# Token-major router scores, reordered routing, eight record buffers, and a first tile table filled by four sequences

**Profiler page.** The page is one execution under the profiler, slowest core; times in us unless marked ns, Lnnn a source line. Parts: engine busy times, 40 slices in busy tenths (PEclk is TensorE's granted clock), DMA queues, the critical chain, the costliest instruction groups (busy, mean ns, idle before and its releaser), DMA issues. The chain is left out here.

```text
span 1142.2 us, 26897 instructions
## 1 busy us (share of the span) xinstructions
PE 993.3 (87%) x6583; PEld 895.8 (78%) x6583; DVE 887.8 (78%) x2559; ACT 816.7 (72%) x2060; POOL 552.0 (48%) x841
## 2 busy tenths in 40 slices
PE   4449999999999999999999999999898467778870
PEld 4349999999999999999999999999544167767870
DVE  5738989898989898989898989898766445556655
ACT  2438888888888888888888888888645147656750
POOL 4224444444444445444544454445307737657674
PEclk9769999999999999999999999999989769989995
DMA  7274545454545454545455545543411286675636
GB/s 172 76 100 116 152 145 137 110 168 129 133 133 146 135 133 133 143 138 152 115 138 161 133 115 151 149 130 83 141 35 43 70 253 176 191 250 166 203 95 220
DMA packets 123269, 159.01 MB, mean 139 GB/s; under 512 B 21547, under 2 KB 76726, under 8 KB 123224
## 3 DMA queue, kind: packets, MB, share of 16 engines
q1 hardware_dynamic: 115416, 147.92, 46.8%
q0 software_dynamic: 4544, 8.47, 2.2%
q10 hardware_dynamic: 3264, 2.10, 0.7%
HBM read 48.89 MB, written 39.67 MB: 78 GB/s over the span
## 5 line engine op out<-in xcount | busy, mean ns | idle before, releaser
L627 POOL TENSOR_SCALAR probs<-probs,inv_sum 128x512 f32<-128x512 f32 (+3 forms) x512 | 268.0, 537 | 408.9 <-DVE inv_sum L750 408.9
L707 ACT ACTIVATE probs<-probs,neg_max 128x512 f32<-128x512 f32 (+3 forms) x512 | 285.2, 567 | 18.6 <-DVE neg_max L765 16.9
L765 DVE CUSTOM_DVE_ANT_0 probs<-ps_scores,mask 128x512 f32<-128x512 f32 (+3 forms) x512 | 238.2, 484 | 27.7 <-issue 13.5
L746 DVE TENSOR_TENSOR pt_lo<-ps_probsT,pt_hi 128x896 fp32r<-128x896 f32 (+1 forms) x256 | 207.8, 823 | 63.4 <-ACT pt_hi L686 59.9
L686 ACT ACTIVATE pt_hi<-ps_probsT 128x896 fp32r<-128x896 f32 (+1 forms) x256 | 166.7, 703 | 107.0 <-PE ps_probsT L861 107.0
L838 PE MATMUL ps_scores<-k_twice,q_both 128*128 128x256 f32 (+2 forms) x512 | 163.6, 330 | 15.3 <-issue 13.5
L92 PE MATMUL ps_out<-pt_hi,v_hi 128*128 128x256 f32 (+2 forms) x512 | 167.2, 327 | 2.3 <-DVE pt_lo L746 2.2
L93 PE MATMUL ps_out<-pt_lo,v_hi 128*128 128x256 f32 (+2 forms) x512 | 166.5, 325 | 0.0
L94 PE MATMUL ps_out<-pt_hi,v_lo 128*128 128x256 f32 (+2 forms) x512 | 166.5, 325 | 0.0
L861 PE MATMUL ps_probsT<-ident,probs 128*128 128x128 f32 x1280 | 160.8, 272 | 0.5 <-POOL probs L627 0.5
L839 PE MATMUL ps_scores<-k_pad,q_both 128*128 128x256 f32 (+2 forms) x512 | 161.2, 325 | 0.0
(11 more groups left out here) (203 smaller groups left out, 2249.5 us busy)
## 6 DMA issues: line engine op xcount, KB each, us to landing
k_twice<-k_hi SPq DMA_DIRECT2D x256, 128.0 KB, 2.3
hT<-split_weights SPq DMA_DIRECT2D x39, 512.0 KB, 3.8
slots<-empty_records SPq DMA_DIRECT2D x32, 520.0 KB, 3.2
w_in<-aw SPq DMA_DIRECT2D x64, 256.0 KB, 2.7
k_pad<-k_lo SPq DMA_DIRECT2D x128, 128.0 KB, 2.4
split_weights<-weight_split SPq DMA_DIRECT2D x32, 256.0 KB, 2.5
tile_in<-slots SPq DMA_DIRECT2D x39, 130.0 KB, 3.2
h_in<-hT SPq DMA_DIRECT2D x8, 512.0 KB, 2.9
```

Source lines behind the costliest of these rows:

```text
L627: nc.gpsimd.tensor_scalar(probs[u][:, at], probs[u][:, at], inv_sum[:, u, k:k + 1], 1.0, ALU.mult, ALU.mult).then_inc(normed, 1)
L707: nc.scalar.activation(probs[u][:, s_cols(qt)], probs[u][:, s_cols(qt)], ACT.Exp, bias=neg_max[:, u, k:k + 1], scale=-1.0, accum_out=row_s ...
L746: nc.vector.tensor_tensor(pt_lo[:, a:b], ps_pt[:, a:b], f32(pt_hi[:, a:b]), ALU.subtract).then_inc(pt_lo_done, 1)
L765: nc.vector.tensor_tensor_reduce(probs[u][:, s_cols(qt)], ps_s[k % 2][:, 0:WIDTH[qt]], mask[:, S - WIDTH[qt]:S], -SM_SCALE, HUGE, ALU.add, ...
```

**Starting point.**

| | before |
|---|---|
| median of 3 runs | 1143.24 us |
| profiled execution, its own time | 1143.93 us |
| its span in the trace | 1142.2 us |
| TensorE (PE) busy | 993.3 us (87%) |
| VectorE (DVE) busy | 887.8 us (78%) |
| ScalarE (ACT) busy | 816.7 us (72%) |
| GpSimd (POOL) busy | 552.0 us (48%) |
| mean granted TensorE clock | 0.947 of full speed |

**Computes.**

```python
# x: 8 x 512 x 128 (B, S, D); 16 heads of 64; 8 experts of width 512; TOP_K = 2
mod = (silu(c) @ wmod)                       # sa, ca, ga, sb, cb, gb; ga and gb kept away from 0
h = layernorm(x) * (1 + ca) + sa
x = x + ga * attention(h)                    # causal, W_K, W_Q, W_V, W_O
h = layernorm(x) * (1 + cb) + sb             # 4096 tokens
score = relu(h @ rw1 + rb1) @ rw2 + rb2      # 4096 x 8
gate  = softmax(score of the best two experts, -inf elsewhere)
out   = sum over e of gate[:, e] * (relu(h @ W1[e] + b1[e]) @ W2[e] + b2[e])
x = x + gb * out
```

**Modification.** It touches the preparation, the attention's start, and `mix_experts`:

- EARLY goes from 5 sequences to 4, so that the first table has 9 whole tiles instead of 13 and tile 0 waits for 32 scatters instead of 40; tile 9 waits for the other 32. POOL does 16 of the 32 early ones inside the routing loop, 4, 6 and 6 ahead of the last three `ln_rstd`. The later ones go four to each step of the tile loop.
- The router scores come out of TensorE with tokens on the partitions (16 small matmuls), so the step over `scoresT`, its transposes and its copy are gone. Slots are found one routing step earlier, `ln_rows` stands ahead of `find_slots`, and ScalarE's `gate_acc` and `exp_gap` come last in its step. The last group's position and slots move from the tile loop into the routing loop.
- Biases are kept in SBUF and copied from there for each tile, and not from a table in HBM that the attention's start wrote. The gates' rows are made by a transpose in the preparation.
- Eight buffers for records and biases instead of six. The store and the reload of x are in eight pieces, one per tile, instead of one each.
- At the end DVE adds the two answers, and not POOL.

```diff
-EARLY = 5
+EARLY = 4
 FULL_TILES = (CHOICES * EARLY * S - E * (TILE - 1) + TILE - 1) // TILE
@@ preparation
-                sp.dma_start(keep["rb2"][:], dram["rb2"].rearrange("(e a) -> e a", a=1)).then_inc(r_loaded, 16)
+                sp.dma_start(keep["rb2"][:], dram["rb2"].unsqueeze(0).to_broadcast([P, E])).then_inc(r_loaded, 16)
+            sp.wait_ge(gates_ready, 1)
+            sp.dma_start(dram["gate_rows"], gates[:]).then_inc(gates_stored, 16)
+            vec.wait_ge(gates_turned, 1)
+            nc.vector.tensor_copy(gates[:], bank[3][0:B, 0:D]).then_inc(gates_ready, 1)
-            pe.wait_ge(weights_lo, 3)
+            pe.wait_ge(weights_lo, 4)
+            pe.wait_ge(mod_step, 5)
+            nc.tensor.transpose(bank[3][0:B, 0:D], mod[:, GATE_B, :], ident[:]).then_inc(gates_turned, 1)
@@ attention, sync
-            with nc.allow_non_contiguous_dma("tables of biases and gates"):
-                sp.dma_start(dram["bias_rows"][:, :, 0:D], dram["b2"].unsqueeze(1).to_broadcast([E, P, D])).then_inc(tables, 16)
-                sp.dma_start(dram["bias_rows"][:, :, D:BIASES].rearrange("e p k -> p e k"), keep["b1"][:]).then_inc(tables, 16)
-                sp.dma_start(dram["gate_rows"].rearrange("b d -> d b"), keep["mod"][:, GATE_B, :]).then_inc(tables, 16)
@@ mix_experts, sync
-        IN, W1S, OUT = 6, 4, 4
+        IN, W1S, OUT = 8, 4, 4
+        PER_STEP = [4, 6, 6]
+            sp.dma_start(biases[:, :, 0:D], dram["b2"].unsqueeze(0).to_broadcast([P, E, D])).then_inc(bias_loaded, 16)
-                sp.dma_start(bias_in[i % IN][:], dram["bias_rows"][bass.ds(e, 1), :, :].rearrange("a p n -> p (a n)")).then_inc(tile_in[i % IN], 16)
+                sp.dma_start(bias_in[i % IN][:], biases[:, bass.ds(e, 1), :].rearrange("p a n -> p (a n)")).then_inc(tile_in[i % IN], 16)
-                if i == 2:
-                    sp.wait_ge(ln["rows"], B)
-                    sp.dma_start(dram["rows"].rearrange("(n p) d -> p n d", p=P), x[:]).then_inc(rows_stored, 16)
-                if i == FULL_TILES + IN:
-                    sp.wait_ge(rows_stored, 16)
-                    sp.dma_start(x[:]..., dram["rows"]...).then_inc(rows_loaded, 16)
+                if 1 <= i <= B:
+                    b = i - 1
+                    sp.wait_ge(ln["rows"], b + 1)
+                    sp.dma_start(dram["rows"][b * S:(b + 1) * S, :]..., x[:, tiles_of(b), :]).then_inc(rows_stored, 16)
+                if FULL_TILES < i <= FULL_TILES + B:
+                    b = i - FULL_TILES - 1
+                    sp.wait_ge(rows_stored, B * 16)
+                    sp.dma_start(x[:, tiles_of(b), :]..., dram["rows"][b * S:(b + 1) * S, :]...).then_inc(rows_loaded, 16)
@@ mix_experts, gpsimd
             for b in range(LAG, B):
-                if b == B - 1:
-                    scatter_sequence(0)
+                if b > LAG + 2:
+                    scatters(PER_STEP[b - LAG - 3])
                 ln_rstd(nc, pool, keep, ln, b, tiles_of(b))
-            for b in range(1, EARLY):
-                scatter_sequence(b)
+            scatters(CHOICES * EARLY * NT - sum(PER_STEP))
             for i in range(1, N + 3):
 ...
-                take = 2 * CHOICES if i < 3 else CHOICES
-                for b, t, k in late[:take]:
 ...
-            for b in range(B):
-                pool.wait_ge(back[b], CHOICES * 16)
-                nc.gpsimd.tensor_tensor(acc[:, b, :], acc[:, b, :], f32(hT[:, b, 0, :]), ALU.add).then_inc(both, 1)
+                scatters(4)
@@ mix_experts, scalar: the order in a step
-            copy_rows(b); gate_acc(s + 1); relu of b; exp_gap(group_ending(s - 4)); ln_modulate and ln_hi of s - 1
+            copy_rows(b); relu of b; ln_modulate and ln_hi of s - 1; gate_acc(s + 1); exp_gap(group_ending(s - 3))
@@ mix_experts, vector
-                nc.vector.tensor_scalar(scoresT[:], ps_score[0:E, :], keep["rb2"][:, 0:1], None, ALU.add).then_inc(scoreT_ready, 1)
-                nc.vector.tensor_copy(score[:, tiles_of(b), :], ps_scoreT[:, 0:NT * E]...).then_inc(score_ready, 1)
+                nc.vector.tensor_tensor(score[:, tiles_of(b), :], ps_score[:, 0:NT * E].rearrange("p (t e) -> p t e", t=NT),
+                                        keep["rb2"][:].unsqueeze(1).to_broadcast([P, NT, E]), ALU.add).then_inc(score_ready, 1)
             for s in range(LAG, B + LAG + 1):
+                g = group_ending(s - 3)
                 if s < B:
                     add_and_measure(nc, vec, keep, s, ps_turn[0][:])
+                    ln_rows(nc, vec, keep, ln, s, s)
+                if g is not None:
+                    find_slots(g)
                 if 0 <= s - 1 < B:
                     ln_split(vec, keep, ln, s - 1)
-                if b >= 0:
-                    copy_scores(b)
-                g = group_ending(s - 4)
-                if g is not None:
-                    find_slots(g)
-                if s < B:
-                    ln_rows(nc, vec, keep, ln, s, s)
+                if s - LAG < B:
+                    copy_scores(s - LAG)
                 if g == COUNTED[0]:
                     whole_tiles()
-                if b >= 0 and group_ending(b) is not None:
-                    pick(group_ending(b))
+                if group_ending(s - LAG) is not None:
+                    pick(group_ending(s - LAG))
             for i in range(N + 3):
                 if i == 2:
-                    find_slots(len(PICKS) - 1)
-                if i == 3:
                     other_tiles()
@@ at the end
+                    vec.wait_ge(back[b], CHOICES * 16)
+                    nc.vector.tensor_tensor(acc[:, b, :], acc[:, b, :], f32(hT[:, b, 0, :]), ALU.add).then_inc(both, 1)
@@ mix_experts, tensor
-                for f in range(FT):
-                    pe.wait_ge(rectified, b * FT + (f + 1))
-                    last = nc.tensor.matmul(ps_score[0:E, :], keep["rw2"][:, f, :], relu[b % 2][:, f, :], start=(f == 0),
-                                            stop=(f == FT - 1))
+                pe.wait_ge(rectified, b * FT + FT)
+                for t in range(NT):
+                    for f in range(FT):
+                        last = nc.tensor.matmul(ps_score[:, t * E:(t + 1) * E], relu[b % 2][:, f, t * P:(t + 1) * P], keep["rw2"][:, f, :],
+                                                start=(f == 0), stop=(f == FT - 1))
-                g = group_ending(s - 4)
-                if s >= LAG + 1:
-                    turn_scores(s - LAG - 1)
-                if g is not None:
-                    position(g)
+                if group_ending(s - 3) is not None:
+                    position(group_ending(s - 3))
-                if i == 1:
-                    position(len(PICKS) - 1)
```

More of the change, by code:

```diff
@@ L120, in build @@
             rw1=sb("rw1_split", [P, 2, F], F32R),
-            rw2=sb("rw2_sb", [P, FT, E]), rb1=sb("rb1_sb", [P, FT]), rb2=sb("rb2_sb", [E, 1]),
+            rw2=sb("rw2_sb", [P, FT, E]), rb1=sb("rb1_sb", [P, FT]), rb2=sb("rb2_sb", [P, E]),
             b1=sb("b1_sb", [P, E, FT]),
@@ L233, in prepare @@
         rw1_raw = sb("rw1_raw", [P, F])
[L234 removed]
+        sign, size, gates = sb("gate_sign", [P, 2, B]), sb("gate_size", [P, 2, B]), sb("gates", [B, D])
         bank = [part.enter_context(nc.psum_tensor(f"prep_bank{i}", [P, 512], F32)) for i in range(8)]
@@ L243, in prepare @@
         staged = sem("first_staged")
+        gates_turned, gates_ready, gates_stored = sem("gates_turned"), sem("gates_ready"), sem("gates_stored")
         emptied = sem("emptied")
@@ L508, in attention @@
         cleared = sem("cleared")
-        filled, tables = sem("slots_filled"), sem("tables_stored")
+        filled = sem("slots_filled")
         piece, piece_split = sb("weight_piece", [P, 2, P]), sb("weight_split", [P, 2, 2, P], F32R)
@@ L941, in mix_experts @@
         w2 = sb("w2_split", [P, E, FT, 2, D], F32R)
+        biases = sb("biases", [P, E, BIASES])
         gate_b = sb("gate_b_rows", [P, B, D])
@@ L953, in mix_experts @@
             relu = [routing(f"relu{q}", [P, FT, S]) for q in (1, 0)][::-1]
-            scoresT = routing("scoresT", [E, S])
         def over_sequence(b):
@@ L969, in mix_experts @@
         ps_turn = [pb(f"ps_turn{q}") for q in range(2)]
-        ps_score, ps_ln, ps_scoreT = ps_y[0], ps_y[1], ps_turn[1]
+        ps_score, ps_ln, ps_place = ps_y[0], ps_y[1], ps_turn[1]
         ln, added = keep["ln2"], keep["residual"]["added"]
         hidden, rectified = sem("hidden"), sem("rectified")
-        scored, scoreT_ready, score_turned, score_ready = (
-            sem(n) for n in ("scored2", "scoreT_ready", "score_turned", "score_ready"))
+        scored, score_ready = sem("scored2"), sem("score_ready")
         consts, step_done, gap_ready, exp_ready = (sem(n) for n in ("consts", "step_done", "gap_ready", "exp_ready"))
@@ L980, in mix_experts @@
         table_ready = sem("table_ready")
-        w2_loaded, gates_loaded = sem("w2_loaded"), sem("gates_loaded")
```

(92 more changed lines are left out.)

23 lines of the change are left out of this document (5 added, 18 removed).

**After the run.** The edit saved 3.3% of the run time.

The changed kernel takes 1105.22 us (median of 4 runs, 1102.92 to 1106.25) where the kernel before takes 1142.30 us (4 runs, 1141.02 to 1144.5): a ratio of 0.9671, with a 95% interval of 0.9647 to 0.9694. It is faster by about 37 us. The prediction said 1126 us and a range of 1112 to 1137 us: the direction was right, the size was not, by more than the range allowed.

A forecast was written before the change was run, and what follows sets the result against it. POOL was taken to set the pace behind the attention. Tile 38 loaded 11 us earlier, 3 to 4 us from buffers and 2 us at the end, less up to 1 us of waits, gave about 17 us less: 1126 us, range 1112 to 1137.

The forecast's parts named there:

- waits in the preparation: Before the attention: extra waits in the preparation were to cost up to 1 us.
- Eight buffers: Tile loop: eight buffers may take 3 to 4 us off the load of tile 38, forecast near 1084 us.
- the pace of the kernel before: Tile loop up to tile 38: 4.5 us per tile before; 29 tiles at 4.3 to 4.5 us make 125 to 130 us.
- Tile 9 near 957 us: Second table's first tile: waits for all 64 scatters and is loaded near 957 us; tile 13 was loaded at 983.02 us.
- Six steps of four scatters and two answers: Between first answer and tile 9's load: six such steps, at 1.27 us each scatter or answer, take 46 us.
- the first answer: Behind the attention: with x stored in pieces, the first answer goes out at 909 us, 28 us earlier.
- the forecast of 895 to 900 us: End of the routing loop: it must end before TensorE can start a tile, near 895 to 900 us.
- The store of x: At tile 0: storing the whole of x fills the DMA engines, so the first answer goes out only at 937.13 us.
- The routing loop: Behind the attention: the routing loop gives up its pass over scoresT; its steps were to shorten, no separate size given.
- four more tiles behind the gate: Tile loop after tile 9: four more tiles cost 17 to 18 us; tile 38 is still loaded 11 us earlier.
- The last stage: At the end: DVE operations of 1.67 us beside POOL's adds become shorter but more, 2 us less.
- The way to slower that the prediction named: Routing and tile loops: find_slots waits for ScalarE, scatters start late, 29 tiles run at 4.9 us: 1148 us; slower 0.05.

**Why the prediction was right in direction and 21 us off in size.**

The main cause of the measured outcome is that three waits went: one of TensorE at the attention's start, behind the writes of three tables; one of every tile for a free record buffer; and one for x stored and read back whole. With the three writes put back at the attention's start, and nothing else, the changed kernel takes 1119.5 us instead of 1105.2: 14.3 us. With six buffers instead of eight it takes 1133.8 us: 28.6 us. With x stored and read back in one transfer it takes 1112.1 us: 6.9 us. Against them stands one part of the change that costs: with the first table again filled by five sequences it takes 1089.8 us, so four sequences cost 15.4 us. The four numbers net to 34.4 us of the 37 us, but each was taken alone out of the full kernel, and waits overlap, so their near agreement is not a proof that nothing else matters.

- **The attention was taken as untouched.** The prediction allowed up to 1 us for waits in the preparation and added nothing for the tables that the attention's start no longer writes. This is the missing step: the attention ends 15.7 us earlier (800.15 against 815.86 us). In the trace of the kernel before, PE does nothing from 66.8 to 80.28 us, and over 60 to 80 us the DMA engines are 99% busy at 112 GB/s. The write of gates alone, 4 KB in 1024 pieces of 4 bytes, costs 7.1 us; how the rest divides between the pieces of 16 bytes and the 512 KB of b2 is open. The waits in the preparation, which the forecast did allow for, are small: the first copies of the keys are issued at 51.29 us instead of 51.02. The Trainium skill, "DMA: Bandwidth & Descriptors", section "Rules for kernel authors", says that a strided last dimension lowers to one descriptor per element; that agrees with this trace, where the stretch from 57 to 82 us has 2280 packets under 512 bytes before, 352 after, and 1232 with the 1024 pieces of gates alone put back.
- **Eight buffers were given 3 to 4 us.** This is the term that was mis-sized: they are worth 28.6 us. The prediction took the pace of the kernel before, 4.5 us per tile, as set by POOL. But POOL's own work for a tile is a copy of 0.61 us and two scatters of answers of 1.43 and 0.98 us with gaps of 0.16, 0.30 and 0.06 us, in all 3.55 us. The rest of the 4.5 us was waiting: in the kernel before PE stops eight times for a load between 1025 and 1095 us, 9.5 us in all. A tile's buffer comes free when its answers have landed, some three steps after the tile was begun and a scatter's landing later (3.4 us in the middle of the loop of the kernel before), and the next load needs 3.1 us to land there. As an estimate from these rows, three to four steps of 3.55 us and the two landings make 17 to 21 us; six buffers at POOL's pace last 21.3 us, which leaves nothing for a late transfer, and eight last 28.4 us. What the runs show is the outcome: in the changed kernel with six buffers PE waited 11.9 us for loads in 70 us and a tile took 4.61 us; with eight it did not wait and the pace is 3.52 us, POOL's own.
- **Tile 9 near 957 us: right by luck, as two errors cancel.** The forecast had the first tile of the second table, which waits for all the scatters, loaded near 957 us; the load was issued at 956.59 us. But the attention's end had moved, so counted from it the load came 15.5 us later than forecast (156.4 against 141.1 us). Six steps of four scatters and two answers at 1.27 us each were forecast at 46 us and took 45.8 (907.65 to 953.49 us). The late part is in front of them: the first answer goes out 107.5 us behind the attention's end, forecast as 93. Most of that is TensorE's start: it begins tile 0 at 92.1 us behind the attention's end (892.25 us), where the forecast of 895 to 900 us meant 79 to 84.
- **The store of x was blamed for the late first answer.** The prediction took the store of the whole of x as the reason why tile 0's answers went out 22.9 us after its load. With x in pieces they still go out 21.0 us after it. But TensorE begins tile 0 only 5.6 us after the load there, as it first has to end the routing loop, and 2.4 us after it before. From TensorE's start of tile 0 to the first answer it is 20.5 us in the kernel before, 15.4 us after the change, and 17.0 us in the changed kernel with x in one transfer again. So the store explains 1.6 of these 5.1 us. The 15.4 us are the pipeline filling over four tiles; from 886.6 to 907.7 us the mean granted clock is 0.68 (0.57 in the kernel before, from 914.2 to 937.1 us). What else made the start slower before was not isolated.
- **The routing loop was expected to shorten.** Up to the last ln_rstd it is 7.9 us longer. Taking POOL's wait for the transfer of b2 out of its first step, 13.3 us long, gives 3.8 us at the end; the last ln_rstd comes 2.8 us sooner, but 2.0 of them arise in a step that was as short in another kernel which kept the wait. With DVE's filling of the first table behind the last ln_rstd, where it falls with five sequences, the last step is 2.5 us shorter. The rest was not split. The score matmuls did not get shorter either: 3.6 us in a step before, 3.7 us after. And the mean granted clock over this stretch is 0.81 instead of 0.94; why, stays open.
- **Most of the earlier start is given back at the second table.** The prediction let the smaller first table start sooner and then wait for all scatters at tile 9. This mechanism is right, and stronger than forecast. The prediction charged 17 to 18 us for four more tiles behind the gate and still counted the early start a gain; with five sequences the kernel is 15.4 us faster, so the move from five to four was a loss on its own. Of 14.5 us between the two profiled spans, 12.3 lie behind the second table's first load, where 25 tiles are left and not 29, and 2.8 us in that load being sooner; up to 1.9 us may be the routing step that varies without the fifth sequence. The earlier load of tile 0 bought little, as TensorE began it only 2.1 us sooner than with five. Tile 9 has to wait for all 64 scatters, and POOL issues them and the answers in one order: 64 scatters are 64 scatters, and fewer ahead of tile 0 only puts more between the answers. What the smaller first table really took away was work to do while the last scatters land: POOL stood still 7.5 and 3.75 us there.
- **The last stage** was forecast 2 us shorter. From the first read of the answers to the end it takes 22.6 us instead of 26.3: 3.7 us. DVE's operations take 0.60 us each instead of 1.67 us beside POOL's adds; in the kernel before, too, they drop to 0.60 us once POOL's adds end at 1133.5 us. From the load of tile 38 to the end only 0.8 us is saved, since the answers are read 23.2 us after that load instead of 20.3. The Trainium skill, "GPSIMD Engine Reference", section "Key points", says that GpSimd shares its SBUF interfaces with VectorE; the 1.67 us beside POOL and 0.60 us without it agree.

The way to slower that the prediction named, a routing loop that does not shorten, did come about, and was outweighed, but not for the reason given. That reason was that find_slots waits for ScalarE's exponential; from 800 to 892 us DVE has no wait for it in the trace of the changed kernel. The other half, tiles at 4.9 us, did not come about either: they take 3.52 us.

**What to carry to other kernels.**

Read a kernel's start as closely as its end: a side task of 4 KB in tiny pieces, issued just ahead of transfers that the first iteration needs, held TensorE up for 6 us here, and the profile shows it only as an idle engine beside DMA engines that are busy at a low rate. Before taking a loop's pace as an engine's limit, add up that engine's work for one iteration; if the pace is longer, compare the time from a buffer's use to its reuse with the number of buffers times the pace. And where one in-order engine has to do all of a set of jobs before a gate opens, starting the consumers sooner gains nothing unless they have work enough to fill the time until the gate.

**What the runs showed of the hardware.**

- 1024 pieces of 4 bytes from SBUF to HBM, ahead of the keys' copies in the same queue, made the issue of four copies last 6.89 us instead of 2.40 us and the kernel 7.1 us longer; with 1024 pieces of 16 bytes and the broadcast of b2 besides, PE stood 13.9 us instead of 6.0 us.
- Two buffers more raised the DMA share in the tile loop from 0.65 to 0.83 and the rate from 197 to 250 GB/s; the loop, which had waited for loads, then ran at POOL's pace.
- With a 13 us wait of POOL taken out of the routing loop, TensorE ran at the lower of its two clock levels where it had run at the higher one: the 128x512 matmuls from 810 us on took 0.63 us each instead of 0.39 us. Of the 6.6 us that the next ln_rstd came sooner, 0.8 us were left one step later. What lowered the clock was not found.
